# Layer 3's attention: the order of scores, row maxima and side work is read from a table of turns

## The edit

Group 0 keeps its order. For groups 1 to 15 the placing by shares goes, and three or four streams are merged by a string of letters, one string for each group: `q` takes the next of the group's own items (two `s` of the next quad, then `pv`, with `mt`, `rt` at the places they had), `f` the next fill of the group after (with its `mt` and the combining of maxima `mf`), `e` the next item of side work, `w` the next piece of the expert weights. The order within each stream stays. The items themselves, their buffers and waits stay as they are.

```diff
+TURNS3 = (
+    'qqfeqfeqqqqfeqqqqfefqqqefqqfqfqqfqffqqqfqfqefqqfqqqfqqfqfeqqqfqeqqfff',
+    'qefqqqfqqqfefqqqqfqqfqefqqqqfqqffefqqqqfeqqfqfeqqfqefqqfqfefqqqfqqffq',
+    'eqfqqqfqqqfqqqqfefqqqqffqqfqqfqffeqqqqfqfqqfqqfqfqefqqqqqfqqfqfff',
+    'qqqfqqfqqfqqqqeqfqfqeqeqeqqeqfqqqqqfqfqffefqeqefqqqeefqqqqfqfqfqeefqfqffff',
...
+    'qqqfqqfqqfqqqqffqqfqqffqqfqfqqfqqqqfqfqqfqqfqfqqfqfqqqfqqfqff',
+    'qqfqfqqqqfqqqqfffqqqfqfqqfqqfqqfqqqqfqfqqfqqfqfqqfqfqqqfqqfqff',
+    'qqqwqqwqqwqqwqqwqqwqqwqqwqqwqqqqqeeqqqeqqqeqqqqeeqqq',
+)
...
-    for G in range(PHASES):
+    for G in range(1):
...
+    for G in range(1, PHASES):
+        b, g = divmod(G, GROUPS)
+        mine = [q for q in quads if q[0] == G]
+        q_items = []
+        for i, quad in enumerate(mine):
+            if G * len(mine) + i + 1 < len(quads):
+                q_items += [("s", *quads[G * len(mine) + i + 1], z) for z in range(2)]
+            q_items.append(("pv", *quad))
+            if i == 0:
+                q_items.append(("mt", G, 1))
+            if i == 1:
+                q_items.append(("rt", G - 1, 1))
+            if i == TPC + 1:
+                q_items.append(("rt", G, 0))
+        side = []
+        if g == 0 and b > 0:
+            side = output(b - 1, range(CHUNKS))
+        if g == 1 and b + 1 < B:
+            side = rotated(b + 1, 0) + values(b + 1, 0) + rotated(b + 1, 1)
+        if g == 2 and b + 1 < B:
+            side = heads(b + 1, 0) + values(b + 1, 1)
+        if g == 3 and b + 1 < B:
+            side = heads(b + 1, 1)
+        if G == PHASES - 1:
+            side = output(B - 1, range(CHUNKS - 1))
+        pieces = [("we", i) for i in range(WE_PIECES)] + [("wg",)] if G == PHASES - 1 else []
+        streams = {"q": iter(q_items), "f": iter([name for name, _ in fills(G + 1)] if G + 1 < PHASES else []),
+                   "e": iter([name for name, _ in side]), "w": iter(pieces)}
+        for turn in TURNS3[G - 1]:
+            order.append(next(streams[turn]))
```

More of the change, by code:

```diff
@@ L1216, in spread @@
     return out
+TURNS3 = (
+    'qqfeqfeqqqqfeqqqqfefqqqefqqfqfqqfqffqqqfqfqefqqfqqqfqqfqfeqqqfqeqqfff',
+    'qefqqqfqqqfefqqqqfqqfqefqqqqfqqffefqqqqfeqqfqfeqqfqefqqfqfefqqqfqqffq',
+    'eqfqqqfqqqfqqqqfefqqqqffqqfqqfqffeqqqqfqfqqfqqfqfqefqqqqqfqqfqfff',
+    'qqqfqqfqqfqqqeqfqfqeqeqeqqeqfqqqqqfqfqffefqeqefqqqeefqqqqfqfqfqeefqfqffff',
+    'qeqqfeqqqqfeqqqqfefqqqfqefqqfqqfqffqqfqqfefqqfqfqqqfqqfqfeqqqfqeqqfff',
+    'qefqqqfqqqfefqqqqfqqfqefqqqqfqqffefqqqqfeqqfqfeqqfqefqqfqfefqqqfqqffq',
+    'eqfqqqfqqqfqqqqfefqqqqffqqfqqfqffeqqqqfqfqqfqqfqfqefqqqqqfqqfqfff',
+    'qqqfqqfqqfqqqeqfqfqeqeqeqqeqfqqqqqfqfqffefqeqefqqqeefqqqqfqfqfqeefqfqffff',
+    'qeqqfeqqqqfeqqqqfefqqqfqefqqfqqfqffqqfqqfefqqfqfqqqfqqfqfeqqqfqeqqfff',
+    'qefqqqfqqqfefqqqqfqqfqefqqqqfqqffefqqqqfeqqfqfeqqfqefqqfqfefqqqfqqffq',
+    'eqfqqqfqqqfqqqqfefqqqqffqqfqqfqffeqqqqfqfqqfqqfqfqefqqqqqfqqfqfff',
+    'qqqfqqfqqfqqqeqfqfqeqeqeqqeqfqqqqqfqfqffefqeqefqqqeefqqqqfqfqfqeefqfqffff',
+    'qqqfqqfqqfqqqqffqqfqqffqqfqfqqfqqqqfqfqqfqqfqfqqfqfqqqfqqfqff',
+    'qqfqfqqqqfqqqqfffqqqfqfqqfqfqqfqqqqfqfqqfqqfqfqqfqfqqqfqqfqff',
+    'qqqwqqwqqwqqwqqwqqwqqwqqwqqwqqqqqeeqqqeqqqeqqqqeeqqq',
+)
 def attention_order3():
```

## What the kernel has to compute

```python
xh = x.reshape(B, S, H, D)                    # B, S, H, D = 4, 1024, 16, 16 in this kernel
q_in = _apply_rope(xh, sin, cos).reshape(B, S, E)
k_in, v_in = q_in, x
q = (q_in @ Wq.T + bq).reshape(B, S, H, D)    # k, v alike
scores = jnp.einsum('bqhd,bkhd->bhqk', q, k) * scale
scores = jnp.where(causal[None, None], scores, -inf)
attn = jax.nn.softmax(scores, axis=-1)
ctx = jnp.einsum('bhqk,bkhd->bqhd', attn, v).reshape(B, S, E)
attn_out = ctx @ out_proj_w.T + out_proj_b
x1 = _layer_norm(x + attn_out, ln1_w, ln1_b)
```

## The kernel as it stood

| | us |
|---|---|
| median of 3 executions (2210.45 to 2215.06) | 2210.61 |
| profiled execution, its own time | 2219.09 |
| its span in the trace | 2217.3 |
| TensorE busy | 1997.2 (90%) |
| VectorE busy | 1423.9 (64%) |
| ScalarE busy | 1173.9 (53%) |
| GpSimd busy | 348.7 (16%) |

### Its profile

How to read it: one execution, slowest core, us unless ns; L and a number is a source line. 1 busy time by engine, 2 the same in 40 slices (tenths; PEclk the granted TensorE clock), 3 DMA queues, 4 the chain that set the end, 5 groups by cost and what they waited for, 6 DMA issues and landing times. The chain is left out here.

```text
span 2217.3 us, 36321 instructions
## 1 busy us (share of the span) xinstructions
PE 1997.2 (90%) x13216; PEld 1486.6 (67%) x13216; DVE 1423.9 (64%) x3112; ACT 1173.9 (53%) x2127; POOL 348.7 (16%) x444
## 2 busy tenths in 40 slices
PE   8899978999999999999967888988988988759996
PEld 6788847888888888888855344444544444336775
DVE  1577646767677676767754566666775677537776
ACT  0344436868777786868722355455555556612321
POOL 0222100000000000000022012031130111014554
PEclk9899989999999999999986599889988999869998
DMA  4301120000000000000013213221221323110110
GB/s 147 95 13 67 37 80 10 11 1 20 10 11 20 1 20 1 11 1 10 30 49 69 53 30 51 37 57 35 45 36 35 58 49 74 39 57 29 58 43 24
DMA packets 69694, 84.47 MB, mean 38 GB/s; under 512 B 15416, under 2 KB 60304, under 8 KB 69264
## 3 DMA queue, kind: packets, MB, share of 16 engines
q1 hardware_dynamic: 68192, 81.23, 14.8%
q10 hardware_dynamic: 1328, 0.92, 0.2%
HBM read 39.91 MB, written 16.78 MB: 26 GB/s over the span
## 5 line engine op out<-in xcount | busy, mean ns | idle before, releaser
L1909 DVE TENSOR_REDUCE soft_mx<-soft_bank 128x1 f32<-128x512 f32 (+3 forms) x640 | 377.4, 631 | 141.3 <-PE soft_bank L1613 87.0
L1787 ACT ACTIVATE soft_pT<-soft_psS 128x1024 f32<-128x1024 f32 (+3 forms) x384 | 292.7, 811 | 184.4 <-PE soft_psS L1644 140.2
L1082 DVE TENSOR_TENSOR attn_pT<-attn_ring,attn_pT 128x512 fp32r<-128x512 f32 (+1 forms) x320 | 218.5, 683 | 134.2 <-ACT attn_pT L1003 134.1
L1003 ACT ACTIVATE attn_pT<-attn_ring 128x512 fp32r<-128x512 f32 (+1 forms) x320 | 193.9, 606 | 136.5 <-PE attn_ring L951 69.3
L1060 DVE TENSOR_REDUCE attn_nmax<-attn_psS 128x1 f32<-128x616 f32 x256 | 203.5, 796 | 56.0 <-PE attn_psS L83 54.3
L1603 PE MATMUL soft_bank<-keep_ks,soft_qs 48*128 48x512 f32 (+3 forms) x768 | 168.1, 458 | 62.7 <-DVE soft_mx L1909 60.3
L993 ACT ACTIVATE soon_prob<-soon_prob,attn_rinv 128x616 f32<-128x616 f32 x256 | 203.7, 831 | 0.0
L984 ACT ACTIVATE soon_prob<-attn_psS,attn_nmax 128x616 f32<-128x616 f32 x256 | 200.0, 785 | 5.5 <-DVE attn_nmax L1060 5.1
L1603 PEld LDWEIGHTS soft_bank<-keep_ks,soft_qs 48*128 48x128 f32 x768 | 78.3, 205 | 175.7 <-DVE soft_mx L1909 134.1
L951 PE MATMUL attn_ring<-share_ident,soon_prob 128*128 128x128 f32 (+1 forms) x1280 | 191.2, 272 | 1.0 <-DVE attn_pT L1082 0.6
L1658 PE MATMUL soft_psO<-soft_pT,soon_prob 128*32 128x512 f32 (+3 forms) x1536 | 187.4, 563 | 0.0
(11 more groups left out here) (324 smaller groups left out, 4264.6 us busy)
## 6 DMA issues: line engine op xcount, KB each, us to landing
soft_qs<-pass_qk SPq DMA_DIRECT2D x180, 64.0 KB, 2.3
keep_ks<-pass_qk SPq DMA_DIRECT2D x180, 64.0 KB, 2.4
x_layer<-attn_xn SPq DMA_DIRECT2D x12, 512.0 KB, 2.9
fold_x_all<-in_x SPq DMA_DIRECT2D x4, 1024.0 KB, 13.3
keep_xT<-in_xT SPq DMA_DIRECT2D x4, 1024.0 KB, 6.5
out<-moe_acc SPq DMA_DIRECT2D x16, 256.0 KB, 2.2
share_xs<-x_layer SPq DMA_DIRECT2D x3, 1024.0 KB, 5.6
share_xs<-x_layer SPq DMA_DIRECT2D x6, 512.0 KB, 3.8
```

Source lines behind the costliest of these rows:

```text
L1003: nc.scalar.activation(pT[0][0:rows, g % PT_RING, :], ring[at["p", u, j] % RING][0:rows, :], ACT.Copy).then_inc(p_hi, 1)
L1082: nc.vector.tensor_tensor(pT[1][0:rows, g % PT_RING, :], ring[at["p", u, j] % RING][0:rows, :], pT[0][0:rows, g % PT_RING, :].bitcast(F32) ...
L1787: nc.scalar.activation(pT[:, (2 * u + z) % 4, :, 0:wd], psS[z][:, :, 0:wd], ACT.Exp, scale=SCALE3).then_inc(exp_done, 1)
L1909: nc.vector.tensor_reduce(heads, bank[at[name] % RING3][:, 0:len(zs) * wd].rearrange("p (z w) -> p z w", w=wd), X, ALU.max).then_inc(dve_r ...
```

## Measured

The kernel now needs 1.2% less time.

| | before | after |
|---|---|---|
| median | 2210.53 us | 2183.33 us (2178.27 to 2194.44) |
| ratio to before | | 0.9879, 95% interval 0.9855 to 0.9903 |
| profiled execution, span | 2217.3 us | 2180.1 us |

The change makes the kernel 27 us faster. The gain doesn't lie in the mean clock of an execution: at a mean granted clock of 0.931 five executions of the kernel before, taken beside the experiments, took from 2208.0 to 2217.5 us, two of the changed kernel 2181.9 and 2184.8 us. An execution over 1.5% above the fastest of its kernel is left out of a ratio; that is one in this document, of 2193.25 us, with halved exponentials in the table's order.

What follows compares the result with a forecast made beforehand. The prediction took TensorE as nearly the whole limit, with only its idle time to win. From 2210.6 us it took 18 us of the fills' wait on maxima and nothing for exponentials, giving 2193 us, range 2165 to 2217 us.

Steps and rivals of the forecast that it cites:

- What bounds the stage: Where the change acts, TensorE is nearly the whole limit, busy 43.06 to 46.84 us of 50 us; order wins only its idle time.
- The term that carried the sum: Fills between scores and values: lone fills find banks read, so 18 us of their 44.6 us wait on maxima go.
- The term that was left out: Scores' 15.2 us wait on exponentials stays, as runs of four quad-stream items put scores behind exponentials again.
- The clock: Granted clock was 0.80 in the idler stretch, 1.00 in the denser; a denser order could win some us, in range only.
- The strongest way to slower: Ends of groups: late maxima stall 1 us each over 15 groups, about 2225 us; slower by over 0.2% had chance 0.23.

## Looking back

### Why the prediction was right about the sign and the range, and wrong about the cause

The forecast was 2193 us, 18 us less than before; the change gave 2183 us, 27 us less.

- **What bounds the stage.** TensorE was named as the limit and its idle time as all that an order can win. That held for the larger part: groups 1 to 15 issue the same 5302 matmuls before and after, and of the 33.0 us by which they got shorter between the two profiled executions 25.1 us are TensorE's idle time (82.5 to 57.4 us). The other 7.9 us are its busy time, at a granted clock of 0.91 before and 0.93 after.
- **The term that carried the sum failed.** The forecast took 18 us from the fills' 44.6 us of waiting for maxima that VectorE reads out of the ring of three banks, as a fill that stands alone would find its banks read. That wait fell by 6.4 us in the stretch it was read from and by 7.6 us over all of groups 1 to 15. With the maxima halved, so that VectorE reads faster, the table's order was still 28 us ahead (2155.7 against 2127.2 us). With fills alone moved to the table's places the kernel took 2228 us, 18 us more than before (3 us more at a like mean clock of 0.930), and that wait rose from 47.1 to 55.3 us. Fills that stand alone were not the gain.
- **The term that was left out is the main cause.** The forecast left the scores' 15.2 us of waiting for exponentials as they were, since runs of four items of the group's own stream would put scores behind exponentials again. That wait fell to 1.9 us in the stretch shown, and from 18.1 to 3.0 us over groups 1 to 15: 15.1 of the 25.1 us of idle time, the largest fall of any wait. With the exponentials halved in both kernels, the table's lead in idle time shrank by 9 us, as much as its lead in that wait did, and its lead in time from 1.2% to 0.2% (ratio of the two 0.998, 0.994 to 1.001); at like clock it shrank less, from 27 to 12 us. At such a wait in the trace of before, the scores stood on TensorE with nothing between them and the scores ahead, while ScalarE, which runs one list, had a copy of 0.6 us to do ahead of the exponential they waited for; at the same place the changed kernel has transposes for side work and a product with V between, and the scores don't wait.
- **Where it acts.** In the ten groups with eight or more pieces of side work to place, TensorE's idle time fell by 26.9 us; in the five with four or none it rose by 1.8 us. With side work alone at the table's places the kernel took 2192.4 us, 18 us less (10 to 14 us at like clock), though scores then waited 17.8 us for exponentials, as before (18.1 us); there it was the fills' wait that fell, from 47.1 to 28.9 us, and waits of side work that rose. So the places of the side work can pay without the main cause. With fills alone moved the exponentials' wait fell to 8.7 us at the price of the fills' own; only with both streams moved did both waits fall. How the part not due to exponentials (12 us at like clock with halved exponentials) splits between the fills' wait, side work's own chain and the exponentials' wait that the halving left was not separated.
- **The clock.** The forecast counted a better clock in the range only. At one mean granted clock, 0.931, executions of the two kernels are already 23 to 36 us apart, so the mean clock is not what separates them.
- **The strongest way to slower** was that maxima would reach the next group's scores later and the ends of groups would stall. It didn't come: in groups 1 to 15 scores waited once for the transposed maxima, 2.1 us, before and after. A loss of another kind is there: groups 13 and 14, which hold no side work, took 76.4 us where the kernel before took 67.5 us. Gains elsewhere were larger.

That 2193 us came near 2183 us is in part luck: right sign and range came from a sum whose one term was 18 us where the trace has 8, and whose other term was nothing where it has 15.

### What to carry to other kernels

When one program order feeds several engines, the largest wait in the table need not be the one that a new order shortens most (here the fills' 47.1 us lost 7.6 us, the scores' 18.1 us lost 15.1 us): ask for each wait whether something else could be put in its place. Here the wait on ScalarE went where independent work of TensorE stood between a score and the next score on the same banks. Test it by shortening the suspected instruction in both orders, and read beside the lead that stays how much of the suspected wait stays too, and at which clock.

### What the runs showed of the hardware

TensorE's clock fell to its lower level behind a few short waits, none as long as 1 us. In group 14 of the changed kernel three fills stand in a row; the second and third waited 0.74 and 0.85 us, and a fill 3 us later 0.28 us:

```profile
start us, us, engine line op out<-in xcount [idle before <-releaser]
...
1839.51 0.50 PE L1652 MATMUL soft_bank<-keep_ks,soft_qs 48*128 48x512 f32 x2 [0.74 <-DVE soft_mx L1958]
...
1840.97 0.49 PE L1652 MATMUL soft_bank<-keep_ks,soft_qs 48*128 48x512 f32 x2 [0.85 <-DVE soft_mx L1958]
...
1843.77 0.79 PE L1652 MATMUL soft_bank<-keep_ks,soft_qs 48*128 48x512 f32 x2 [0.28 <-DVE soft_mx L1958]
...
```

```profile
core 0: us, PE busy (x) PEld busy (x) DVE busy (x) ACT busy (x) POOL busy (x), PEclk, DMA share, GB/s
...
1840.00:1842.00 2.00, 1.15 (x15) 0.62 (x10) 1.71 (x3) 0.09 (x1) 0.00 (x0) 1.00 1.00 418
1842.00:1844.00 2.00, 1.65 (x16) 0.81 (x14) 1.94 (x4) 2.00 (x3) 0.00 (x0) 0.92 0.72 187
1844.00:1846.00 2.00, 2.00 (x12) 0.54 (x12) 1.51 (x3) 2.00 (x3) 0.00 (x0) 0.50 0.00 0
...
1852.00:1854.00 2.00, 2.00 (x12) 1.22 (x10) 1.16 (x2) 0.00 (x0) 0.00 (x0) 0.52 0.03 3
1854.00:1856.00 2.00, 2.00 (x16) 0.59 (x16) 0.72 (x3) 1.62 (x2) 0.00 (x0) 1.00 0.00 0
```

A fill's pair of matmuls went from 0.49 to 0.79 us, and the clock stayed at about 0.50 (1.2 of 2.4 GHz) for about 10 us while TensorE was fully busy; then it was 1.00 again. Read so, a clump of fills costs its waits and then some of the time after them; that the waits brought the clock down is argued from this order of events, and a burst of DMA (share 1.00, 418 GB/s) fell into the same 2 us. The Trainium skill, TensorE: Matmul & The Clock Gate, "A second HAM failure mode: psum-queue depth-cycling", says of another kernel that short idle spells of TensorE between groups of matmuls, from going round the banks of PSUM, made its clock swing between half and full. This trace agrees, for one fall and one rise, with idle spells of 0.28 to 0.85 us ahead of the fall.
